# Reordering the first steps of an adaLN block: modulation rows, the q/k split and its stores

### What does this kernel compute?

```python
# x (16, 256, 128), c (16, 128), wmod (128, 768)
mod = (silu(c) @ wmod).reshape(16, 6, 1, -1)
sa, ca, ga, sb, cb, gb = (mod[:, i] for i in range(6))
ga = (2 * (ga >= 0) - 1) * maximum(abs(ga), 0.25)      # gb alike
h = layernorm(x) * (1 + ca) + sa
x = x + ga * attn(h)       # attn: h + out(softmax(q k^T / sqrt(8)) v), q, k, v from layernorm(h)
h = layernorm(x) * (1 + cb) + sb
x = x + gb * ffn(h)        # top 2 of 4 experts, each an encoder layer with its own attention
```

### What was edited?

For sequence 0 TensorE multiplies the column of silu(c), repeated 128 times, by `wmod`, so that its modulation rows arise on all partitions; DVE takes them from PSUM in two portions. The rows of other sequences are still stored to HBM, and are read back one per step. The large load of x moves behind the first stack loads. In steps `u = -4` and `-3` DVE does the split in place of POOL. In all steps the stores of q and k follow part by part, each behind its own semaphore. In the steps before `u = 0` ScalarE (ACT) and POOL form the next unit's normalised x and `h` ahead of the current unit's q copy and split. The slots of these steps are their own. The diff is cut to this core.

```diff
+SLOTS_FIRST = {
+    "v": 0, "h turn": 1, "q, k": 2,
+    "x norm": 0, "h out": 1, "q out": 2, "k out": 2,
+    "h sums": 0, "vx": 1, "h norm": 2, "x sums": 2,
+}
+SLOTS_NEXT = {"x sums": 5}
...
+    def due(self, kind, name, c):
+        if kind is None:
+            return False
+        slots = {'a': SLOTS_A, 'f': SLOTS_F}[kind]
+        if self.static and self.u < 0:
+            slots = {**slots, **(SLOTS_FIRST if self.u < -2 else SLOTS_NEXT)}
+        return c == slots.get(name)
...
-            for i, (lo, hi) in enumerate(MOD_ROWS):
-                for b in range(lo, hi):
-                    sp.dma_start(mod[:, b].rearrange("p r d -> p (r d)"),
-                                 mod_s[b:b + 1, :].broadcast_to([P, 6 * D])).then_inc(s_mod[i], 16)
-                if i == 1:
-                    sp.dma_start(x[:, 4:B], xv[:, 4:B]).then_inc(s_x[1], 16)
+            def load_mod(b):
+                ge(sp, s_mod, 16 * (b - 1))
+                sp.dma_start(mod[:, bass.ds(b, 1)].rearrange("p b r d -> p (b r d)"),
+                             mod_s[bass.ds(b, 1), :].broadcast_to([P, 6 * D])).then_inc(s_mod, 16)
...
-                    sp.wait_ge(s_parts, a + 1)
+                    sp.wait_ge(s_qk, a + 1)
                     alone(sp)
                     ge(sp, s_stack, 32 * (a - 1))
-                    store(n, 0)
-                    store(n, 1)
+                    store(n, 0, 0)
+                    store(n, 1, 2)
+                    sp.wait_ge(s_second, a + 1)
+                    store(n, 0, 1)
+                    store(n, 1, 1)
+                    sp.wait_ge(s_parts, a + 1)
+                    store(n, 0, 2)
+                    store(n, 1, 0)
...
+                if f.static and u == -3:
+                    sp.dma_start(x[:, 4:B], xv[:, 4:B]).then_inc(s_x[1], 16)
+                if f.mods and not (f.static and u == -6):
+                    load_mod(u + 6)
...
+                    if f.static and u == -2:
+                        pool.wait_ge(s_parts, p)
                     ch.link(g.tensor_tensor(rem[:], qk[:], first, ALU.subtract))
-                    ch.link(g.tensor_tensor(second, qk[:], first, ALU.subtract))
+                    g.tensor_tensor(second, qk[:], first, ALU.subtract).then_inc(s_second, 1)
+                    pool.wait_ge(s_second, p + 1)
                     g.tensor_tensor(third, rem[:], second, ALU.subtract).then_inc(s_parts, 1)
...
+                def modulate(b):
+                    if f.static and b == 0:
+                        pool.wait_ge(s_mod0, 1)
+                    else:
+                        pool.wait_ge(s_mod, 16 * b)
+                    alone(pool)
+                    if f.static and b == 0:
+                        pool.wait_ge(s_w, 80)
+                    row = b if f.static else f.pb
+                    pool.wait_ge(s_xh, b + 1)
+                    ge(pool, s_xn, b)
+                    ch.link(g.tensor_tensor(h[:], xh[:], modrow(row, CA), ALU.mult))
+                    g.tensor_tensor(h[:], h[:], modrow(row, SA), ALU.add).then_inc(s_h, 1)
                 if f.prep == 'a':
-                    if isinstance(u, int):
-                        for i, (lo, hi) in enumerate(MOD_ROWS):
-                            if p == lo:
-                                pool.wait_ge(s_mod[i], 16 * (hi - lo))
-                    if isinstance(u, int) and u == -4:
-                        pool.wait_ge(s_w, 80)
-                    if isinstance(u, int) and u == 0:
-                        pool.wait_ge(s_x[1], 16)
-                    pool.wait_ge(s_xh, p + 1)
-                    ge(pool, s_xn, p)
-                    ch.link(g.tensor_tensor(h[:], xh[:], modrow(f.pb, CA), ALU.mult))
-                    g.tensor_tensor(h[:], h[:], modrow(f.pb, SA), ALU.add).then_inc(s_h, 1)
+                    if not (f.static and -4 < u < 1):
+                        modulate(p)
...
+                if f.prep and f.static and u < 0:
+                    modulate(p + 1)
+                if f.prep and not (f.static and u < -2):
                     split()
...
+                            if i == 0 and f.static and u < 0:
+                                norm_x(f, p + 1)
...
+            def modulation():
+                dve.wait_ge(s_mod0p, 1)
+                ve.tensor_copy(mod[:, 0, SA], ps_t[0][:, 0:D])
+                ve.tensor_scalar(mod[:, 0, CA], ps_t[0][:, D:2 * D], 1.0, None, ALU.add).then_inc(s_mod0, 1)
...
+                dve.wait_ge(s_mod0p, 2)
+                rest = ps_t[1][:].rearrange("p (r d) -> p r d", d=D)
+                ve.tensor_copy(mod[:, 0, GA:SB + 1], rest[:, 0:2])
+                ve.tensor_scalar(mod[:, 0, CB], rest[:, 2], 1.0, None, ALU.add)
+                ch.link(ve.tensor_copy(mod[:, 0, GB], rest[:, 3]))
+                gates = mod[:, 0, GA::3]
+                ch.link(ve.tensor_scalar(x2[:], gates, 0.0, 2.0, ALU.is_ge, ALU.mult))
+                ch.link(ve.tensor_scalar(x2[:], x2[:], -1.0, None, ALU.add))
+                ch.link(ve.scalar_tensor_tensor(gates, gates, -1.0, gates, ALU.mult, ALU.max))
+                ve.scalar_tensor_tensor(gates, gates, 0.25, x2[:], ALU.max, ALU.mult).then_inc(s_mod0, 1)
+            def split(b, n):
+
+                dve.wait_ge(s_qk, b + 1)
+                first, second, third = (parts[:, n, :, i] for i in range(PARTS))
+                ch.link(ve.tensor_tensor(rem[:], qk[:], first, ALU.subtract))
+                ve.tensor_tensor(second, qk[:], first, ALU.subtract).then_inc(s_second, 1)
+                dve.wait_ge(s_second, b + 1)
+                ve.tensor_tensor(third, rem[:], second, ALU.subtract).then_inc(s_parts, 1)
...
+                        if f.static and u == -5:
+                            modulation()
...
+                if f.prep and f.static and u < -2:
+                    split(p, m % 2)
...
+            of_unit_0 = csig[:, 1, 0:1].broadcast_to([P, P])
+            te.matmul(ps_t[0][:, 0:2 * D], of_unit_0, wmod[:, 0:2 * D], start=True, stop=True).then_inc(s_mod0p, 1)
             te.matmul(ps_s[0][0:B, :], csig[:, 1], wmod[:, 0:512], start=True, stop=True)
             te.matmul(ps_s[1][0:B, 0:6 * D - 512], csig[:, 1], wmod[:, 512:6 * D], start=True, stop=True).then_inc(s_modp, 1)
+            te.matmul(ps_t[1][:, 0:4 * D], of_unit_0, wmod[:, 2 * D:6 * D], start=True, stop=True).then_inc(s_mod0p, 1)
...
-POOL_A, POOL_F = 44, 38
+POOL_A, POOL_F = 40, 34
```

More of the change, by code:

```diff
@@ L60 @@
 LAG = 3
-MOD_ROWS = (0, 1), (1, 4), (4, B)
 GG = B // 2
@@ L93 @@
 }
-def due(kind, name, c):
-    return kind is not None and c == {'a': SLOTS_A, 'f': SLOTS_F}[kind].get(name)
+SLOTS_FIRST = {
[3 rows of a table added]
+}
+SLOTS_NEXT = {"x sums": 5}
 class Chain:
@@ L146, in __init__ @@
         self.u, self.m = u, m
+        self.static = isinstance(u, int)
         def has(d):
@@ L160, in __init__ @@
         self.ahead = kind(5) if has(5) else None
+        self.mods = kind(6) == 'a' and (phase is not None or 0 <= u + 6)
         self.post = kind(-1) if has(-1) else None
@@ L330, in program @@
         s_modst = sem("s_modst")
-        s_mod = [sem(f"s_mod{i}") for i in range(len(MOD_ROWS))]
+        s_mod = sem("s_mod")
+        s_mod0p = sem("s_mod0p")
+        s_mod0 = sem("s_mod0")
         s_const = sem("s_const")
@@ L351, in program @@
         s_vx = sem("s_vx")
+        s_second = sem("s_second")
         s_parts = sem("s_parts")
@@ L449, in load_wp, with store @@
                              row_d[bass.ds(e, 1), D:].broadcast_to([P, 6 * D])).then_inc(s_wp, 16)
[L451 to L460, removed]
+            def store(n, which, a):
+                slot = sum(count for _, count in RUNS[:a])
+                count = RUNS[a][1]
+                if which == 0:
+                    src = parts[:, n, 0, a].rearrange("p s -> p () s").broadcast_to([P, count, S])
+                else:
+                    src = parts[:, n, 1, 0:count]
+                sp.dma_start(qk_s[which, n, :, slot:slot + count], src).then_inc(s_store, 16)
             def body(f):
@@ L544, in split @@
                     first, second, third = (parts[:, m % 2, :, i] for i in range(PARTS))
+                    if f.static and u == -2:
+                        pool.wait_ge(s_parts, p)
                     ch.link(g.tensor_tensor(rem[:], qk[:], first, ALU.subtract))
-                    ch.link(g.tensor_tensor(second, qk[:], first, ALU.subtract))
+                    g.tensor_tensor(second, qk[:], first, ALU.subtract).then_inc(s_second, 1)
+                    pool.wait_ge(s_second, p + 1)
                     g.tensor_tensor(third, rem[:], second, ALU.subtract).then_inc(s_parts, 1)
-                if f.prep == 'a':
-                    if isinstance(u, int):
-                        for i, (lo, hi) in enumerate(MOD_ROWS):
-                            if p == lo:
-                                pool.wait_ge(s_mod[i], 16 * (hi - lo))
-                    if isinstance(u, int) and u == -4:
-                        pool.wait_ge(s_w, 80)
```

(134 more changed lines are left out.)

### What does the profiler show before the change?

One profiled execution on the slowest core, in us unless ns is written; L12 is line 12 of the kernel. 1 busy time (PEld: TensorE's weight loads), 2 busy tenths in 40 slices (PEclk: granted clock), 3 DMA queues, 4 the chain that ended last, 5 costly groups with the idle time before them and its releaser, 6 DMA issues.

```text
span 917.9 us, 27218 instructions
## 1 busy us (share of the span) xinstructions
PE 782.4 (85%) x8012; PEld 432.4 (47%) x8012; DVE 729.5 (79%) x1794; ACT 636.4 (69%) x1350; POOL 550.9 (60%) x829
## 2 busy tenths in 40 slices
PE   1378788788878788799999999999999999999973
PEld 0223334344334344355556555565555555565542
DVE  3187999989878778788888888888888888899531
ACT  1214878778668668687787787787877877877750
POOL 4654667767655334446577567666666666665464
PEclk9999999999989999999999999999999999999996
DMA  6943334342343345565765765666656657654220
GB/s 191 314 125 118 97 109 123 116 127 81 116 131 103 118 121 178 147 196 167 213 201 151 211 190 171 196 185 192 187 173 211 191 154 215 192 160 145 65 74 12
DMA packets 189942, 141.55 MB, mean 154 GB/s; under 512 B 9508, under 2 KB 178596, under 8 KB 189876
## 3 DMA queue, kind: packets, MB, share of 16 engines
q1 hardware_dynamic: 187604, 139.43, 50.5%
q10 hardware_dynamic: 2272, 1.31, 0.5%
HBM read 99.50 MB, written 40.42 MB: 152 GB/s over the span
## 4 chain that ended last, share of the span: by engine, by line
POOL 31%; issue 27%; PE 21%; DVE 13%; POOLq 2%; DMA 2%; ACT 2%; SPq 0%; DVEq 0%; ACTq 0%
DVE nmax L824 6%; PE ps_c L925 5%; PE ps_t L951 5%; POOL parts L546 4%; POOL rem L545 4%; PE ps_m L1040 2%; POOL z L599 2%; POOL z L598 2%; POOL resid L593 2%; POOL h2t L586 2%; PE ps_f L1055 2%; POOL rstd_r L539 2%; PE ps_s L955 1%; POOL nb L583 1%; POOL z L607 1%
## 5 line engine op out<-in xcount | busy, mean ns | idle before, releaser
L824 DVE TENSOR_REDUCE nmax<-ps_s 128x2 f32<-128x512 f32 x768 | 505.0, 682 | 81.7 <-PE ps_s L955 79.1
L650 ACT ACTIVATE prob<-ps_t 128x512 f32<-128x512 f32 x768 | 431.7, 601 | 129.9 <-PE ps_t L951 117.1
L951 PE MATMUL ps_t<-qst,kst 64*128 64x256 bf16 x1536 | 269.7, 277 | 50.6 <-DVE nmax L824 43.5
L955 PE MATMUL ps_s<-kst,qst 64*128 64x256 bf16 x1536 | 276.8, 283 | 9.2 <-DVE nmax L824 5.3
L925 PE MATMUL ps_c<-prob,vx 128*32 128x256 f32 x3072 | 212.1, 394 | 0.0
L951 PEld LDWEIGHTS ps_t<-qst,kst 64*128 64x128 bf16 x1536 | 98.5, 95 | 226.9 <-DVE nmax L824 112.8
L925 PEld LDWEIGHTS ps_c<-prob,vx 128*32 128x32 f32 x3072 | 83.2, 111 | 69.3 <-issue 32.5
L955 PEld LDWEIGHTS ps_s<-kst,qst 64*128 64x128 bf16 x1536 | 97.7, 95 | 24.5 <-DVE nmax L824 14.1
L545 POOL TENSOR_TENSOR rem<-qk,parts 128x512 f32<-128x512 f32 x48 | 55.8, 1163 | 66.1 <-ACT parts L708 66.1
L1055 PE MATMUL ps_f<-y1T,wp 128*128 128x256 f32 x256 | 71.4, 403 | 4.6 <-ACT hid L685 3.3
L532 POOL TENSOR_TENSOR veps_f<-mv_f,epsc 128x2 f32<-128x2 f32 x32 | 6.2, 195 | 107.5 <-DVE mv_f L763 107.5
(11 more groups left out here) (129 smaller groups left out, 1138.3 us busy)
## 6 DMA issues: line engine op xcount, KB each, us to landing
qst<-qk_s SPq DMA_DIRECT2D x48, 512.0 KB, 4.2
kst<-qk_s SPq DMA_DIRECT2D x48, 512.0 KB, 5.4
wp<-wp_d SPq DMA_DIRECT2D x32, 579.0 KB, 3.9
qk_s<-parts SPq DMA_DIRECT2D x96, 192.0 KB, 3.3
qk_s<-parts SPq DMA_DIRECT2D x96, 128.0 KB, 3.1
rows<-row_d SPq DMA_DIRECT2D x32, 384.0 KB, 4.6
wq<-wq_d SPq DMA_DIRECT2D x32, 193.0 KB, 2.4
mod<-mod_s SPq DMA_DIRECT2D x16, 384.0 KB, 7.1
```

Of the source, the lines that this page charges most:

```text
L650: a.activation(prob[:, c % 8], ps_t[c % 2][:], ACT.Exp, scale=SCALE).then_inc(s_exp, 1)
L824: ve.tensor_reduce(nmax[:, (m if c >= LAG else m + 1) % 2, :, j], ps_s[c % 2][:].rearrange("p (t k) -> p t k", t=NT), AX.X, ALU.max, negat ...
L951: scored = te.matmul(ps_t[c % 2][:, t * S:(t + 1) * S], kst[m][rows_o, r, t * P:(t + 1) * P], qst[m][rows_o, r], start=True, stop=True)
L955: last = te.matmul(ps_s[c % 2][:, t * S:(t + 1) * S], qst[i][rows_o, r, t * P:(t + 1) * P], kst[i][rows_o, r], start=True, stop=True)
```

### How long did it take before?

| | before |
|---|---|
| median of three executions | 919.18 us |
| profiled execution, its own time | 919.71 us |
| span of the profiled execution | 917.9 us |
| PE busy | 782.4 us (85%) |
| DVE busy | 729.5 us (79%) |
| ACT busy | 636.4 us (69%) |
| POOL busy | 550.9 us (60%) |
| granted TensorE clock, mean | 0.98 |
| chain that ended last | POOL 31%, issue 27%, PE 21%, DVE 13% |

### Did it help?

New time over old: 1.0217, so slower.

The changed kernel takes 939.23 us (median of four executions, 937.44 to 940.39) against 919.53 us before (median of four), a ratio of 1.0217 with the 95% interval 1.0191 to 1.0243. It is slower by 19.7 us. The profiled execution took 939.7 us, with a span of 937.9 us.

The account below looks back on a forecast made before the run. The prediction took a serial chain through the preparation of units 0 and 1 as the bound ahead of the first maxima. Savings of 3.9 + 6, about 9.9 us, taken as 9.5, gave 909.7 us, range 906 to 914.

Parts of the forecast that it names:

- The chain of the first units: Ahead of the first row maxima: serial preparation of units 0 and 1, not any engine, sets their start at 46.44 us.
- the summed terms: Preparation of units 0 and 1: 3.9 us from unit 0's earlier sums plus 6 us from two shorter periods, about 9.9 us.
- Unit 0's rows by matmul: Start of unit 0's h: without the HBM trip for modulation rows, its sums start near 15 us, about 3.9 us earlier.
- Each of two periods: From one unit's sums to the next, units 0 and 1: 13.9 us falls by roughly 3 us, 6 us for two.
- The first loads of the stacked q and k: Stacks requested at 40.43 us before: with parts stored singly, this leg ends near 36 us, adding nothing to unit 1's preparation.
- What shortens that chain: From first maxima to the kernel's end: later steps stay nearly unchanged, so the end moves by as much, about 9.9 us.
- The way to the slower side: All 48 steps: extra semaphore and piecewise stores at 0.25 us each cost 12 us, giving about 922 us; slower had chance 0.05.

### Why was the prediction wrong?

The main cause of the 19.7 us is where the code lies. The change adds 15 instructions to VectorE's program ahead of its loop over the expert steps, and at each of that loop's five jumps back VectorE now stops for 4.0 to 4.2 us in place of 0.4. With 15 idle instructions (writes to an unused tile) ahead of the loop as the only change, the old kernel had the same five stops and took 947.7 us, 28.2 us more than without them. With 36 idle instructions added to the changed kernel, the stops were gone and it took 911.46 us, 27.8 us less than the changed kernel's 939.23. The old kernel with its loops at the same places (51 idle instructions) took 919.17 us, so the change itself wins about 7.7 us; 9.5 had been forecast.

That the stop is a fetch of instructions is inferred from one of the two instruction queues: it carried 58 packets in place of 33 in both kernels with five stops. The Trainium skill, "Runtime: NRT & Kernel Launch", section "Instruction fetch mechanics", says that a taken branch to a target outside the window of loaded instructions has to fetch it by DMA before the engine goes on. By that rule a loop can stop at its jump back; the trace agrees, with 4.1 us at each of five jumps. Which instructions were held at a jump, no trace shows.

Point by point:

- **The chain of the first units sets the start of the maxima, and its shortening reaches the steps behind it.** Right. The first exponential of the scores starts at 66.53 us in place of 75.72, and the first expert step on VectorE is 10.2 us ahead; 9.9 us had been summed up. The closeness is partly luck: the summed terms measured 2.6, 3.2 and 2.7 us, and the first maximum starts 8.5 us earlier. The other 1.7 us arise behind it, and from what stays open.
- **Unit 0's rows by matmul win 3.9 us.** The mechanism was right and the size off: 2.6 us. The sum itself was wrong: VectorE's (DVE's) wait of 6.21 us less 3 us of new work is 3.2 us, and POOL's wait of 2.90 us lies within the same stretch. The new work, unit 0's rows and gates, took 2.75 us, close to its price. But the rows that go to HBM now start at 10.27 us in place of 9.18 and take 3.75 us in place of 2.73, so that DVE is filled from 8.63 us to the sums at 16.31, apart from a wait of 1.18 us.
- **Each of two periods loses about 3 us.** Right: 10.7 us in place of 13.9, and 11.6 in place of 14.2. A split operation takes 0.69 us on DVE; 0.7 was estimated.
- **The first loads of the stacked q and k no longer set the start.** Right: they are requested at 29.86 us in place of 40.43, and the matmuls on them start at 36.7, near the 36 expected. The first maximum starts at 37.96, right behind VectorE's work on unit 1.
- **"What shortens that chain should move the end by as much, since every later step follows in program order and is otherwise nearly unchanged."** This step failed. The loop's operations are unchanged, and its steps without a stop take the same 16.7 to 17.0 us. But a turn of four steps takes 73.3 us in place of 67.4, because the same instructions lie 15 places further on. 5 x 5.9 = 29.5 us are lost against 10.2 won, which leaves 19.3 of the 19.7 us measured.
- **The way to the slower side was a wait in each of 48 steps for the new semaphore and the piecewise stores.** It did not come: steps of the expert loop without a stop have the same length to 0.04 us. The loss has five places, not 48.

A turn loses more than the stop itself. During the stop TensorE runs out of work, the granted clock behind the first one is about 0.5 for about 7 us, and the step behind a stop takes 18.5 to 19.3 us in place of 16.7.

The mean granted clock fell from 0.980 to 0.929, with 0.50 recorded from 18 to 74 us; that looks like a cause and is not one. The matmuls of the maxima before 62 us take the same time in both kernels, 404 ns in the median; from 446 to 456 us they take 269 ns. One pair each from the timeline, kernel before, then changed:

```profile
52.97 0.60 PE L955 MATMUL ps_s<-kst,qst 64*128 64x256 bf16 x2 [0.21 <-DVE nmax L824]
```

```profile
44.47 0.60 PE L1034 MATMUL ps_s<-kst,qst 64*128 64x256 bf16 x2 [0.21 <-DVE nmax L896]
```

The record of before says 1.00 in that stretch, yet its matmuls are as slow, and the old kernel with 51 idle instructions, recorded at 0.50 over the same stretch and at 0.939 in the mean, took 918.97 us in that execution, the old time. The record differs there, not the speed.

### What carries over to other kernels?

An edit ahead of a loop also moves the loop's code, and that can cost or win more than the edit itself. Look for "issue" waits that come once in each turn, at the first instruction behind the jump back, and for a changed packet count on the instruction queues. If they appear, shift the loop by a few dozen idle instructions in a stretch where the engine waits anyway, before judging the edit. Then look again: the shift that removed the stops here brought one of 2.6 us in another loop.

### What did the runs show of the hardware?

The places (instruction counts of VectorE's compiled program) and the stops at the jumps back:

| kernel | attention loop, 338 long, starts at | stop | expert loop, 287 long, starts at | stop |
|---|---|---|---|---|
| before | 196 | none | 915 | 0.4 us |
| changed; before + 15 | 211 | none | 930 | 4.1 us, five times |
| before + 51; changed + 36 | 247 | 2.6 us, once | 966 | 0.4 us |

Suppose that instructions are fetched in pieces of 128, that three pieces are held, and that VectorE's program begins 70 places into a piece. The expert loop then starts at place 89, 104 and 12 of a piece in the three rows, and the attention loop at 10, 25 and 61. Three pieces hold 384 instructions, and only the two placements that stop run beyond that: 104 + 287 = 391 and 61 + 338 = 399. This is inferred from the table, with the 70 chosen to fit (64 to 78 do), and pieces of 126 to 133 fit as well, or 92 to 95 with four held. No run moved a loop across a boundary that was foretold from it.

The same section of the Trainium skill speaks of blocks of 16 KiB, or 256 instructions, and a window of two; these six placements do not fit that, wherever the blocks start, and the measurement decides. The packets of queue q14 are 8.2 KB on average (0.27 MB over 33 in the kernel before), half such a block.
